# A graph layer whose edge plan is counted by row histograms, with the path chosen ahead of the first edge group

**Trace summary.** One profiled execution on the slowest core, in us unless ns is written; L12 is line 12 of the kernel. 1 busy time (PEld: TensorE's weight loads), 2 busy tenths in 40 slices (PEclk: granted clock), 3 DMA queues, 4 the chain that ended last, 5 costly groups with the idle time before them and its releaser, 6 DMA issues.

```text
span 949.6 us, 30795 instructions
## 1 busy us (share of the span) xinstructions
PE 889.2 (94%) x8161; PEld 800.6 (84%) x8161; DVE 791.7 (83%) x2784; ACT 447.0 (47%) x888; POOL 637.7 (67%) x612
## 2 busy tenths in 40 slices
PE   0486999999999999999999999999999999999985
PEld 0365899998998998998998989989989989989984
DVE  7803698898888988888988888889889888889887
ACT  0112455555554545545555545555455455555432
POOL 6876677677677667677677776777776776777300
PEclk9876999999999999999999999999999999999998
DMA  3126799889898898898898888898988988988862
GB/s 76 28 62 160 178 223 229 222 220 239 224 227 229 220 232 222 219 236 223 223 228 224 229 226 227 212 242 220 230 224 221 234 226 219 230 225 222 202 163 85
DMA packets 382846, 194.26 MB, mean 205 GB/s; under 512 B 186314, under 2 KB 360450, under 8 KB 382818
## 3 DMA queue, kind: packets, MB, share of 16 engines
q1 hardware_dynamic: 252439, 110.33, 48.5%
q10 hardware_dynamic: 111306, 64.04, 22.4%
q0 software_dynamic: 19072, 19.57, 10.2%
HBM read 142.00 MB, written 51.80 MB: 204 GB/s over the span
## 4 chain that ended last, share of the span: by engine, by line
PE 90%; DVE 3%; issue 2%; DMA 1%; POOL 1%; ACT 1%; SPq 0%; ACTq 0%; DVEq 0%
PE ps_nh L821 19%; PE ps_new L793 17%; PE ps_nh L785 10%; PE ps_msg L766 10%; PE ps_s L717 7%; PE ps_eh L734 5%; PE ps_node L775 4%; PE ps_eh L754 3%; PE ps_eh L748 3%; PE ps_er L705 3%; PE ps_s L748 2%; PE ps_er L726 2%; PE ps_s L707 1%; PE ps_node L665 1%; PE ps_eh L736 1%
## 5 line engine op out<-in xcount | busy, mean ns | idle before, releaser
L597 POOL DMA_INDIRECT edge_recv<-in_x,gather_ids x204 | 215.0, 1054 | 126.3 <-PE ps_s L707 73.1
L601 POOL DMA_INDIRECT sender<-in_x,gather_ids x204 | 227.9, 1117 | 64.1 <-issue 51.3
L606 POOL DMA_INDIRECT edge_recv<-in_x,gather_ids x188 | 192.8, 1025 | 60.9 <-issue 60.2
L821 PE MATMUL ps_nh<-onehot,windows 128*128 128x128 f32 x1568 | 216.3, 281 | 0.0
L821 PEld LDWEIGHTS ps_nh<-onehot,windows 128*128 128x128 f32 x1568 | 189.9, 191 | 11.9
L793 PE MATMUL ps_new<-wn_sb,nhid 128*128 128x64 f32 x1568 | 196.6, 269 | 0.7
L990 ACT ACTIVATE nhid<-ps_nh,bn_c 128x512 f32<-128x512 f32 x196 | 134.4, 687 | 129.5 <-PE ps_nh L821 128.2
L793 PEld LDWEIGHTS ps_new<-wn_sb,nhid 128*128 128x128 f32 x1568 | 190.2, 192 | 1.7 <-ACT nhid L990 1.6
L1252 DVE TENSOR_TENSOR y<-ps_new,xt 128x512 f32<-128x512 f32 x98 | 67.3, 686 | 63.5 <-PE ps_new L793 63.4
L1303 DVE TENSOR_TENSOR onehot<-place,in_block 128x1024 f32<-128x1024 f32 x98 | 120.0, 1224 | 0.0
L785 PEld LDWEIGHTS ps_nh<-node_t,wn_xx 64*128 64x128 f32 x1568 | 95.4, 188 | 21.9 <-issue 17.2
(11 more groups left out here) (117 smaller groups left out, 1264.3 us busy)
## 6 DMA issues: line engine op xcount, KB each, us to landing
windows<-messages SPq DMA_DIRECT2D x784, 65.0 KB
xt<-in_x SPq DMA_DIRECT2D x195, 128.0 KB
out<-res ACTq DMA_DIRECT2D x97, 256.0 KB
messages<-rec ACTq DMA_DIRECT2D x94, 260.0 KB
xwin<-in_x SPq DMA_DIRECT2D x188, 96.0 KB
edge_recv<-in_edge_attr ACTq DMA_DIRECT2D x97, 128.0 KB
rel_b<-rels SPq DMA_DIRECT2D x47, 256.0 KB
edge_recv<-in_x,gather_ids POOLq DMA_INDIRECT x392
```

What stands on the lines that cost most here:

```text
L597: pool.indirect_dma_start(out=edge_recv[:, s, u, D:2 * D], out_offset=None, in_=x, in_offset=bass.IndirectOffsetOnAxis(ap=gather_ids[:, s, ...
L601: pool.indirect_dma_start(out=sender[:, s, u * D:(u + 1) * D], out_offset=None, in_=x, in_offset=bass.IndirectOffsetOnAxis(ap=gather_ids[: ...
L606: pool.indirect_dma_start(out=edge_recv[:, s, u, D:2 * D], out_offset=None, in_=x, in_offset=bass.IndirectOffsetOnAxis(ap=gather_ids[:, s, ...
L821: mm = pe.matmul(ps_nh2[w][:, :].rearrange("p (u b r) -> p b u r", u=U, b=U)[:, b, :, :], windows[:, 1 - s, U * w + b, 0:H], onehot[:, 1 - ...
```

**Timings so far.**

- time, median of 3 runs: 950.65 us (950.27 to 950.83)
- the profiled execution: 951.49 us, span 949.6 us
- TensorE products busy: 889.2 us (94%)
- VectorE busy: 791.7 us (83%)
- ScalarE busy: 447.0 us (47%)
- GpSimd busy: 637.7 us (67%)
- chain that ended last: TensorE 90%, VectorE 3%, issue 2%, DMA 1%, GpSimd 1%

**Task.**

```python
edge_in = concatenate([edge_attr_64, x[dst], x[src]], axis=-1)        # 50000 x 192
h = relu(edge_in @ We1 + be1)                                        # 50000 x 128
new_edges = h @ We2 + be2                                            # 50000 x 64
agg = segment_sum(new_edges, dst, num_segments=100000)
h2 = relu(concatenate([agg, x], axis=-1) @ Wn1 + bn1)
out = layernorm(x + h2 @ Wn2 + bn2, axis=-1)                         # 100000 x 64
```

**Modification.** The block numbers of each row of 400 edges are counted instead of compared one by one: twelve instructions count how many of a row's edges lie below its first block plus 1, 2, ... 12; differences give a histogram of 12 entries, and 12 products take the place of 400. The plan is made ahead of edge group 0, and the path is chosen there. All edge groups run in the fast path, so that steps 0 and 1 stand there too, without node halves; every odd group, 1 and 3 included, places its receivers by products. Groups 0 (both sides) and 1 (senders) are gathered ahead of the choice. The diff, cut to its core:

```diff
-    FIRST_GROUPS = 5
+    FIRST_GROUPS = 2
     PLAN = 32
     EROWS = 125
     ECOLS = E // EROWS
-    PLAN_PARTS = 4
-    assert EROWS * ECOLS == E and N <= PLAN * PLAN * P and NPAIRS == EG and E + P <= EG * GROUP
+    ROWB = 12
+    HIGHS = (N - 1) // (PLAN * P) + 1
+    assert HIGHS <= PLAN and ROWB <= PLAN and EROWS * ECOLS == E and N <= PLAN * PLAN * P and NPAIRS == EG and E + P <= EG * GROUP
 
 
     starts = nc.dram_tensor("starts", [PLAN, PLAN], I32, kind="Internal").ap()
...
         def by_tile(i, s):
-            return s == 1 and not (isinstance(i, int) and i < EARLY)
+            return s == 1
 
...
 
 
 
-        FIRST = 2
+        UNROLLED = 3
         LAST = (NPAIRS - 1 + LAG) // 2
 
         def fast_pairs(eng, step, ahead=0, behind=0):
-            for i in range(FIRST, FIRST + 1 + behind):
+            for i in range(UNROLLED + behind):
                 step(i)
-            with eng.Fori(FIRST + 1 + behind, EPAIRS - 1 - ahead) as i:
+            with eng.Fori(UNROLLED + behind, EPAIRS - 1 - ahead) as i:
                 step(i)
             for i in range(EPAIRS - 1 - ahead, LAST + 1):
...
                 def load_places(i):
-                    if not (isinstance(i, int) and i == EARLY):
-                        sp.wait_ge(pick_made, i - EARLY)
+                    if not is_first(i):
...
                     sp.dma_start(rel_b[:, :], rels[bass.ds(i, 1), :].to_broadcast([P, GROUP])).then_inc(rel_in, 16)
 
-                load_places(EARLY)
-                load_receivers(EARLY)
-                sp.wait_ge(rec_out[0], 16)
-                sp.wait_ge(rec_out[1], 16)
-                load_windows(0, first_edges(0), 0, False)
-                load_x(0, 0, False)
+                load_places(0)
+                load_receivers(0)
 
...
                             .then_inc(gathered[s], 16)
 
-            for i in range(EARLY):
-                for s in range(2):
-                    gather_group(i, s, True)
-            gather_group(EARLY, 0, True)
+            gather_group(0, 0, True)
+            gather_group(0, 1, False)
 
             def fast():
-                gather_group(EARLY, 1, False)
-
                 def gather(i):
                     gather_group(i, 0, True)
                     gather_group(i, 1, False)
...
         @block.tensor
         def _(pe):
-            def plan_count(c):
-
-                pe.wait_ge(plan_onehots, 2 * c + 2)
-                for e in range(c * ECOLS // PLAN_PARTS, (c + 1) * ECOLS // PLAN_PARTS):
-                    mm = pe.matmul(ps_under, is_hi[:, e, :], under_lo[:, e, :],
-                                   start=(e == 0), stop=(e == ECOLS - 1))
+            def plan_count():
+
+                pe.wait_ge(plan_onehots, 3)
+                for k in range(ROWB):
+                    mm = pe.matmul(ps_under, is_hi[:, k, :], under_lo[:, k, :], start=(k == 0), stop=(k == ROWB - 1))
                 mm.then_inc(plan_counted, 1)
 
...
                 mm.then_inc(faults_summed, 1)
 
             pe.wait_ge(s_const2, 3)
             pe.matmul(ps_be2n, be2_c[:, :].to_broadcast([D, P]), wn1_a[:, :], start=True, stop=True).then_inc(we2_joined, 1)
             pe.wait_ge(we2_ready, 1)
+            plan_sum()
 
...
                 hide_edges(i, s)
                 message_edges(i, s)
 
-            edge_group(0, 0)
-            plan_count(0)
-            edge_group(0, 1)
-            plan_count(1)
-            plan_count(2)
-            edge_group(1, 0)
-            plan_count(3)
-            turn_edges(1, 1)
-            plan_sum()
-            hide_edges(1, 1)
-            message_edges(1, 1)
-
             def fast():
                 def add_messages(i, s, w):
...
 
             for e, t in enumerate((src, dst)):
-                act.dma_start(end_ids[:, 0:FIRST_GROUPS, e, :],
-                              t[0:FIRST_GROUPS * GROUP].rearrange("(g p u) -> p g u", p=P, u=U))\
-                   .then_inc(first_ids_in, 16)
+                act.dma_start(end_ids[:, 0, e, :], t[0:GROUP].rearrange("(p u) -> p u", u=U)).then_inc(first_ids_in, 16)
+            with nc.allow_non_contiguous_dma(reason="ids of one group by tile"):
+                for e, t in enumerate((src, dst)):
+                    act.dma_start(end_ids[:, 1, e, :], t[GROUP:2 * GROUP].rearrange("(u p) -> p u", u=U))\
+                       .then_inc(more_first_in, 16)
 
             act.activation(warm[:, :], eps[:, :], ACT.Sqrt, bias=eps[:, 0:1]).then_inc(warmed, 1)
             act.wait_ge(first_ids_in, 32)
-            for g in range(2):
-                stage_ids(g, g, 0)
-            for s in range(2):
-                load_rows(0, s)
+            stage_ids(0, 0, 0)
             act.wait_ge(ids_padded, 1)
...
             act.wait_ge(we2_turned, 1)
             act.activation(we2_t[:, :], ps_we2_t, ACT.Copy).then_inc(we2_copied, 1)
             act.wait_ge(we2_joined, 1)
             act.activation(be2n_b[:, :], ps_be2n, ACT.Copy)
             act.activation(we2n[:, :], ps_we2n, ACT.Copy).then_inc(we2_ready, 1)
-            edge_groups(0)
             act.wait_ge(ids_laid, 4)
-            edge_groups(1)
+            stage_ids(2, 0, 1)
 
             def fast():
                 def halve_receivers(i):
 
-                    act.wait_ge(xwin_in, 16 * U * (i - EARLY + 1))
-                    if not (isinstance(i, int) and i == EARLY):
+                    act.wait_ge(xwin_in, 16 * U * (i + 1))
+                    if not is_first(i):
...
                             store_half(h - 2, 1 - s)
                         if edges_too:
                             stage_ahead_fast(i, s)
+                        if s == 0 and is_first(i):
+                            halve_receivers(0)
                         if s == 1 and has_edges(i + 1):
...
+            dve.tensor_copy(count_to[:, :], count_i[:, :]).then_inc(counts_moved, 1)
 
             dve.wait_ge(plan_in, 32)
-            dve.tensor_scalar(blk_hi[:, :], dstp[:, 0:ECOLS], (P * PLAN).bit_length() - 1, None,
-                              ALU.arith_shift_right).then_inc(plan_step, 1)
-            dve.tensor_scalar(blk_lo[:, :], dstp[:, 0:ECOLS], P.bit_length() - 1, PLAN - 1,
-                              ALU.arith_shift_right, ALU.bitwise_and).then_inc(plan_step, 1)
-            dve.tensor_tensor(in_order[:, :], dstp[:, 0:ECOLS], dstp[:, 1:ECOLS + 1], ALU.is_gt)\
-               .then_inc(plan_step, 1)
-            dve.wait_ge(plan_step, 7)
-            dve.tensor_copy(hi16[:, :], blk_hi[:, :]).then_inc(plan_step, 1)
-            dve.tensor_copy(lo16[:, :], blk_lo[:, :]).then_inc(plan_step, 1)
-            dve.tensor_reduce(faults[0:EROWS, 0:1], in_order[:, :], AX_X, ALU.max).then_inc(faults_made, 1)
-            dve.wait_ge(plan_step, 9)
-
-            def plan_onehot(c):
-
-                n = ECOLS // PLAN_PARTS
-                e = slice(c * n, (c + 1) * n)
-                dve.tensor_tensor(is_hi[:, e, :], hi16[:, e].unsqueeze(2).to_broadcast([EROWS, n, PLAN]),
-                                  count_to[:, 0:PLAN].unsqueeze(1).to_broadcast([EROWS, n, PLAN]), ALU.is_equal)\
-                   .then_inc(plan_onehots, 1)
-                dve.tensor_tensor(under_lo[:, e, :], lo16[:, e].unsqueeze(2).to_broadcast([EROWS, n, PLAN + 1]),
-                                  count_to[:, :].unsqueeze(1).to_broadcast([EROWS, n, PLAN + 1]), ALU.is_lt)\
-                   .then_inc(plan_onehots, 1)
+            dve.tensor_scalar(blk[:, :], dstp[:, 0:ECOLS], P.bit_length() - 1, None, ALU.arith_shift_right)\
+               .then_inc(blk_made, 1)
+            dve.wait_ge(blk_made, 1)
+            dve.tensor_copy(row_first[:, :], blk[:, 0:1]).then_inc(row_first_made, 1)
+            dve.wait_ge(row_first_made, 1)
+            dve.tensor_scalar(blk16[:, :], blk[:, :], row_first[:, 0:1], None, ALU.subtract).then_inc(blk16_made, 1)
+            dve.tensor_scalar(row_blk[:, :], count_i[:, 0:ROWB], row_first[:, 0:1], None, ALU.add).then_inc(rows_split, 1)
+            dve.wait_ge(blk16_made, 1)
+            dve.wait_ge(plan_blank, 4)
+
+            for k in range(1, ROWB + 1):
+                if k > 2:
+                    dve.wait_ge(rows_below, k - 2)
+                dve.tensor_scalar(is_below[:, k % 2, :], blk16[:, :], float(k), None, ALU.is_lt, ALU.add,
+                                  accum_out=row_below[:, k:k + 1]).then_inc(rows_below, 1)
+            dve.wait_ge(rows_split, 1)
+            dve.tensor_scalar(row_hi[:, :], row_blk[:, :], PLAN.bit_length() - 1, None, ALU.arith_shift_right)\
+               .then_inc(rows_split, 1)
+            dve.tensor_scalar(row_lo[:, :], row_blk[:, :], PLAN - 1, None, ALU.bitwise_and).then_inc(rows_split, 1)
+            dve.wait_ge(rows_below, ROWB)
+            dve.tensor_tensor(row_count[:, :], row_below[:, 1:ROWB + 1], row_below[:, 0:ROWB], ALU.subtract)\
+               .then_inc(rows_counted, 1)
+            dve.wait_ge(rows_split, 3)
+            dve.wait_ge(counts_moved, 1)
```

(184 more changed lines are left out.)

19 lines of the change are left out of this document (9 added, 10 removed).

**Estimate beforehand.** TensorE was taken to bound the kernel from about 100 us on; verdict at 26 us, 1 us branch and two 16.6 us pairs turn group 4 at 60 instead of 80.17 us, so 950.65 becomes about 931 us (924 to 940).

**After the run.** The edit saved 2.3% of the run time.

The time is 929.9 us (927.83 to 930.31) against 950.74 us before (medians of four runs each): a ratio of 0.9773, with a 95% interval of 0.9754 to 0.9792. The profiled execution took 929.51 us, its span is 927.7 us.

What follows compares the result with a forecast made beforehand.

Steps and rivals of the forecast that it cites:

- TensorE bounds the kernel from about 100 us on: Long stretch after set-up: TensorE busy 300.00 of 300 us, its work untouched by the change, beginning about 20 us earlier.
- The twelve counts: On VectorE in the set-up: 125x400 elements each, 5 to 7 us for all, from 5.38 to about 13 us.
- The verdict: End of the plan in the set-up, on which the path is chosen: about 26 us instead of 73.06 us.
- the small steps behind the counts: Between counts and verdict: 13 us allowed for these steps together with the 12 products on TensorE.
- two pairs of edge groups: Groups 0 to 3 in the fast path, without node work beside them: about 16.6 us per pair.
- the turn of group 4: Set-up, behind verdict, branch and two pairs: 26 + 1 + 2 x 16.6 = 60 us instead of 80.17 us.
- the branch: Choice of path between the verdict and the first pair of edge groups: 1 us allowed.
- the pace after the change is set by the verdict: Set-up after the change: groups 0 to 3 wait for the plan, so group 4's turn was summed from the verdict.
- the account of the gain: Set-up: the sum followed verdict, branch and two pairs to group 4's turn, starting TensorE's stretch about 20 us earlier.
- the slowed gathers: GpSimd gathers during one-hot builds: 3.20 us against 0.94 us otherwise, said to slow edge groups 0 and 1 as well.

**Why the prediction was right, and what it left unseen.**

The main cause: the eight one-hot builds on VectorE, about 3.5 us each, are gone from the set-up, and with them the hold-up of GpSimd's gathers. With the histogram put into the old kernel and nothing else changed, the time was 931.18 us, against 929.9 us for the whole change and about 950.7 us before. With the new order alone, the builds kept, it was 949.24 us. So about 19 of the 21 us are the histogram's. By the medians the new order adds 1.3 us to the histogram, and 2.1 us to the kernel before; the intervals hardly set either apart from nothing.

Before the change GpSimd issued the 40 gathers of groups 0 to 4 back to back, and eight of them took 3.09 to 4.01 us instead of 0.94 us, 19.4 us too long together. The longest and the last of the 40, from the timeline of the kernel before:

```profile
36.33 4.01 POOL L597 DMA_INDIRECT edge_recv<-in_x,gather_ids  x1 [0.30 <-issue]
...
75.34 0.94 POOL L601 DMA_INDIRECT sender<-in_x,gather_ids  x1 [0.30 <-issue]
```

The last ended at 76.28 us; with the histogram alone it ended at 57.09 us, 19.2 us earlier.

- That TensorE bounds the kernel from about 100 us on, and that the change only moves where this stretch begins, was right: TensorE was busy for 300.00 of 300 us before and after, and the first node product moved by 21.67 us of the 21.9 us that the span lost.
- The twelve counts were to end at about 13 us; they ended at 12.7 us, 0.49 us apart. The verdict was to come at about 26 us and came at 23.41 us: the small steps behind the counts took 10.7 us where 13 us had been allowed.
- After the change, two pairs of edge groups run alone between the choice of path and the turn of group 4, with no node work beside them. They were to take 16.6 us each behind 1 us for the branch. They took 18.45 us and 15.78 us, behind 1.3 us. In the first, two products of one shape took 1.22 us where the second pair has 0.70 us, though the granted clock reads 1.00 around both; why is open. The second contains a wait of 3.67 us for the last gathers of group 4. The errors partly cancelled, which was luck: group 4 was forecast at 60 us and turned at 58.95 us.
- That the pace after the change is set by the verdict was right: with the counts done twice, the verdict came 5.87 us later, group 4 5.92 us later, and the time was 934.57 us.
- The step that failed is the account of the gain. The prediction gave all of it to the early verdict and choice, and put the slowed gathers down as a remark on groups 0 and 1, outside the sum. The runs show that the early choice was not needed. In the old order the 40 gathers are what the set-up waits for, so that a delay of one moves all behind it. Once unhindered they are issued by 57.09 us, and group 4 is turned at 60.61 us, 1.7 us behind the kernel after the change, though the verdict there comes only at 51.89 us. The new order exchanges this path for that of the verdict. With the builds kept, the new order turned group 4 at 79.38 us, about as late as before (80.17 us). That the two paths end within 1.7 us of each other once the builds are gone is why the sum, which followed only the second, also gives the time of the histogram alone; nothing in the prediction foresaw that.

How the builds cost time was separated in the old order, with the histogram in place and dead builds whose results nothing reads. With eight of two operands in SBUF the time went back to 951.35 us: eight gathers took 3.09 to 3.75 us instead of 0.94 us, and the last of the 40 ended at 76.05 us, much as before the change. The 400 products were left out there, so they are not the cause. With eight of one operand and the same length no gather was stretched, and the time was 940.33 us: VectorE's own time delayed the verdict by 9.6 us, and the window load behind it held up ScalarE and TensorE. So the builds make two paths late that run side by side: the gathers by about 19 us, and the verdict by about 10 us. The later one sets the time. Ending the hold-up alone would give about 11 of the 20 us in this order, as the other path is late too; the rest comes back only when VectorE's time is freed as well. The dead builds ran 7.2 to 7.7 us later than the old ones, so this division was not measured in the old kernel itself.

The gathers' lengths agree with the Trainium skill, "SBUF — State Buffer", section "SBUF: two separate sides": an instruction of VectorE with two SBUF inputs that starts first takes the port pair that it shares with GpSimd for its whole length, and a GpSimd instruction that reads SBUF waits until it ends. Here each of the eight gathers that began within a dead build of two operands ended 0.80 to 0.83 us after that build, nearly its full 0.94 us.

**What to carry to other kernels.**

Where GpSimd issues indirect gathers, look in the timeline for gathers that end a fixed time after a VectorE instruction (here 0.80 to 0.83 us). A long VectorE instruction then costs its own time on one path and the gathers that it holds up on another, and the later path sets the price. Counting along a sorted row replaces a one-hot of every element by a few passes of one operand; the gathers that began beside the twelve counts took 0.94 to 0.95 us, after a first one of 1.13 us. When a change bundles a cheaper computation with a new order, ask what each would do alone. Here, with the histogram in place, the order moved the verdict from 51.89 to 23.41 us and the time only from 931.18 to 929.9 us, since in the old order the gathers, not the verdict, had set the pace.

**What was not expected of the hardware.**

An instruction of VectorE with one operand and a running sum, of the same 3,200 elements and the same 3.49 us, left the gathers beside it at 0.94 to 0.98 us, while the form with two operands stretched eight of them to 3.09 to 3.75 us: the form of the instruction decided, not how long VectorE was occupied. The two forms differ in operation as well as in the number of operands, and one operand alone may not be enough to spare a gather. In the kernel after the change a gather that began at 14.66 us, while VectorE ran casts of one operand from int32 to float32, took 1.79 us and ended 0.12 us after the last of them (16.45 - 16.33). No run took these casts away, so it is not shown that they were the cause. From its timeline:

```profile
14.54 0.68 DVE L1195 CAST id_rows_f<-id_rows 64x1024 f32<-64x1024 int32 x1
14.66 1.79 POOL L606 DMA_INDIRECT edge_recv<-in_x,gather_ids  x1 [0.31 <-issue]
...
15.25 1.08 DVE L1197 CAST id_rows_f<-id_rows 49x512 f32<-49x512 int32 x2
```

And TensorE, which had the full clock, 2.4 GHz, from 42 to 58 us while busy for 9.24 of 16 us, was granted about half of it, the lower of its two levels, 1.2 GHz, from 58 to 75 us, behind its wait of 3.67 us for group 4. These stretches of the kernel after the change show it (stretch, length, busy us of TensorE, weight loads, VectorE, ScalarE, GpSimd, granted clock, DMA share, GB/s):

```profile
42.00:58.00 16.00, 9.24 (x62) 7.09 (x62) 4.46 (x10) 4.53 (x11) 11.00 (x12) 1.00 0.72 179
58.00:66.00 8.00, 5.15 (x20) 3.65 (x21) 2.33 (x4) 2.75 (x7) 5.11 (x6) 0.52 0.81 188
66.00:75.00 9.00, 8.68 (x32) 6.61 (x31) 3.54 (x8) 1.58 (x3) 6.87 (x8) 0.50 0.31 73
```

The kernel before had the same fall behind its wait for group 4, from 1.00 (62 to 79 us) to 0.52 (80 to 97 us).
